# Vision tower on one core: the final projection and its inverse transform, rearranged

**Profile.** One profiled execution on the slowest core, in us unless ns is written; L12 is line 12 of the kernel. 1 busy time (PEld: TensorE's weight loads), 2 busy tenths in 40 slices (PEclk: granted clock), 3 DMA queues, 4 the chain that ended last, 5 costly groups with the idle time before them and its releaser, 6 DMA issues.

```text
span 1387.2 us, 40498 instructions
## 1 busy us (share of the span) xinstructions
PE 1151.9 (83%) x18183; PEld 660.6 (48%) x18183; DVE 856.4 (62%) x1033; ACT 552.5 (40%) x808; POOL 367.1 (26%) x525
## 2 busy tenths in 40 slices
PE   3659899999969879998996988998899777964696
PEld 3434555555534445555553445555455452323552
DVE  6546567777747566666664856665666561068664
ACT  2136444444446434444443644433344471100150
POOL 6394142021326340202122632220202251100000
PEclk9779799999989998999998999999999998976788
DMA  6269999798427999999962789999997176931001
GB/s 160 58 186 227 249 318 223 184 229 192 115 87 189 237 322 346 323 348 324 338 191 54 204 211 362 349 325 336 299 324 243 21 267 226 406 113 37 2 0 31
DMA packets 154711, 300.29 MB, mean 216 GB/s; under 512 B 32552, under 2 KB 98488, under 8 KB 137604
## 3 DMA queue, kind: packets, MB, share of 16 engines
q1 hardware_dynamic: 131418, 251.63, 59.9%
q0 software_dynamic: 20864, 45.32, 11.5%
q10 hardware_dynamic: 2256, 0.75, 0.2%
HBM read 147.86 MB, written 128.48 MB: 199 GB/s over the span
## 4 chain that ended last, share of the span: by engine, by line
PE 58%; DMA 13%; DVE 10%; ACT 5%; issue 5%; POOL 4%; SPq 3%; ACTq 0%; DVEq 0%; POOLq 0%
PE ps L1615 14%; PE ps L1654 12%; PE ps L1689 7%; PE ps L1677 7%; PE ps L1640 3%; PE ps L1578 3%; POOL arena L1249 2%; PE ps L1542 2%; DMA arena<-arena 2%; DMA inputs<-maps 2%; DMA maps<-arena 2%; DMA arena<-maps 2%; ACT arena L1426 1%; PE ps L1528 1%; PE ps L624 1%
## 5 line engine op out<-in xcount | busy, mean ns | idle before, releaser
L1094 POOL DMA_DIRECT2D arena<-arena x207 | 121.2, 593 | 556.2 <-ACT arena L1443 553.6
L1654 PEld LDWEIGHTS ps<-arena 48*128 48x128 f32 x3072 | 190.4, 197 | 90.4 <-issue 88.1
L1654 PE MATMUL ps<-arena 48*128 48x128 f32 x3072 | 210.9, 288 | 8.9 <-issue 7.3
L1426 ACT ACTIVATE arena<-ps,arena 128x1024 f32<-128x1024 f32 x96 | 112.3, 1202 | 226.9 <-PE ps L1654 202.0
L1435 ACT ACTIVATE ps<-ps 128x1024 f32<-128x1024 f32 x144 | 145.5, 1011 | 107.0 <-PE ps L1615 106.9
L2066 DVE STREAM_TRANSPOSE arena<-ps 128x1024 f32<-128x1024 f32 x96 | 177.1, 1928 | 2.2 <-PE ps L1677 2.2
L1615 PE MATMUL ps<-arena 32*32 32x512 f32 x2944 | 158.9, 639 | 10.8 <-DMA arena<-maps 7.9
L1677 PE MATMUL ps<-arena 32*32 32x512 f32 x3072 | 152.9, 608 | 6.0 <-DVE arena L2053 3.4
L2053 DVE STREAM_TRANSPOSE arena<-arena 128x2048 f32<-128x2048 f32 x64 | 144.2, 2285 | 22.1 <-issue 13.6
L1689 PE MATMUL ps<-arena 128*64 128x96 f32 x2304 | 125.6, 261 | 31.4 <-DVE arena L2066 28.1
L1689 PEld LDWEIGHTS ps<-arena 128*64 128x64 f32 x2304 | 106.2, 144 | 87.7 <-issue 49.6
(11 more groups left out here) (314 smaller groups left out, 1374.5 us busy)
## 6 DMA issues: line engine op xcount, KB each, us to landing
arena<-half_inverse SPq DMA_DIRECT2D x90, 384.0 KB, 10.8
half_inverse<-arena SPq DMA_DIRECT2D x120, 256.0 KB, 4.5
maps<-arena SPq DMA_DIRECT2D x112, 256.0 KB, 4.2
maps<-inputs SPq DMA_DIRECT2D x112, 256.0 KB, 11.4
arena<-maps SPq DMA_DIRECT2D x28, 1024.0 KB, 17.0
maps<-arena SPq DMA_DIRECT2D x28, 1024.0 KB, 11.5
inputs<-maps SPq DMA_DIRECT2D x28, 1024.0 KB, 15.3
arena<-in_mode_w POOLq DMA_DIRECT2D x48, 384.0 KB, 7.2
```

What stands on the lines that cost most here:

```text
L1094: eng.dma_start(dst, src).then_inc((modes_st[batch % 2], last_st, late_st)[part], 16)
L1426: nc.scalar.activation(half(h_out(l, q), h)[:, 1024 * pair:1024 * pair + 1024], ps[:, 2 * pair:2 * pair + 2, :].rearrange("p b n -> p (b n ...
L1654: last = nc.tensor.matmul(ps[:, b, at:at + 128], gtile[s][rows, 4 * b + 2 * h + n, :], iy[rows, :], start=False, stop=(i >= 2 and n == 1))
```

**Starting point.**

| | us |
|---|---|
| three runs | 1385.40, 1394.54, 1395.76 |
| median | 1394.54 |
| the profiled execution's own time | 1389.04 |
| its span in the profile | 1387.2 |
| TensorE, VectorE, ScalarE, GpSimd busy | 1151.9, 856.4, 552.5, 367.1 |
| chain that ended last: TensorE, DMA, VectorE | 58%, 13%, 10% of the span |

**Reference program.**

```python
for i in range(L):                                   # L = 4 layers, 12 modes along each axis
    x1 = _fourier_layer(v, W1, W2)                   # rfft2, complex product per mode, irfft2
    x2 = jnp.einsum('bcxy,cd->bdxy', v, w_w[i]) + w_b[i][None, :, None, None]
    v = x1 + x2
    v = (v - mean) * jax.lax.rsqrt(var + BN_EPS) * bn_g + bn_b      # cut: statistics over batch and x, y
    if i < L - 1:
        v = jax.nn.relu(v)
out = jnp.einsum('bcxy,cu->bxyu', v, q_w) + q_b      # to one channel: 64 images of 64x64
...
h = jnp.concatenate([cls, h], axis=1)                # 65 tokens of 64
h = h + attention(_layernorm(h))
h = h + mixture_of_experts(_layernorm(h))
```

**Patch.** Three things. The projection of a quad writes four column tiles of 32 (by g % 2 and h) and two banks per image half c, where it wrote two column tiles and four banks; so `last_inverse` has two turns for four, ScalarE copies two banks of 128 partitions per half, and each half is stored in four transfers for two. The half inverse goes from `x_last` to `g_last` on the chip, in 12 transfers per side, one per ky, on GpSimd's and ScalarE's queues; `line_d` is gone. The maps for slots 2, 3 and 6 are loaded from the end of the third pass on. Besides, the x inverse comes after k = 5 in the loop for 3, the first y inverse after k = 10 for 9, and the class token's roots stay between ScalarE's copies of the two halves while the first half's come behind both.

```diff
-    line_d = dram("projected_half", [KY, 2, 4, 16, BATCH])
...
         def store_lines(eng, c):
-            for h in range(2):
-                rows = slice(64 * h + 32 * c, 64 * h + 32 * c + 32)
-                eng.dma_start(tok_d[32 * c:32 * c + 32, h:8:2, :], lines[rows].rearrange("p (g n) -> p g n", g=4))\
+            for r in range(4):
+                eng.dma_start(tok_d[32 * c:32 * c + 32, r:8:4, :],
+                              lines[32 * r:32 * r + 32, 1024 * c:1024 * c + 1024].rearrange("p (g n) -> p g n", g=2))\
                    .then_inc(line_st[c], 16)
...
-        EARLY = 9
+        EARLY = 10
...
+        def line_of(c, g, h):
+            at = 32 * (2 * (g % 2) + h)
+            return slice(at, at + 32), 2 * c + g // 2
...
         def last_tile(eng, t):
-            for r in range(4):
-                eng.dma_start(g_last[64 * t + r:64 * t + 4 * KY:4], line_d[:, t, r]).then_inc(gl_in[t], 16)
+            eng.wait_ge(xl_ev, 1)
+            for ky in range(KY):
+                row, at = 64 * t + 4 * ky, 64 * (KYH * (ky % 2) + ky // 2)
+                eng.dma_start(g_last[row:row + 4].rearrange("r g b -> r (g b)").rearrange("r (g b) -> r g b", g=16),
+                              x_last[64 * t:64 * t + 64, at:at + 64]).then_inc(gl_in[t], 16)
...
                 layer_pass(l)
+                if l == PASSES - 1:
+                    for s in range(2):
+                        sp.wait_ge(map_st[s], stores(PASSES, 0))
+                    for k in range(KEPT, 4):
+                        for pair in range(2):
+                            sp.wait_ge(a_full[pair], set_of(l, "out", QUADS - 4 + k, 1) + 1)
+                        stream_load(k)
+                    sp.wait_ge(y_full, QUADS * PASSES)
+                    stream_load(4)
                 sp.wait_ge(xs_ev, 2 * QUADS * (l + 1))
                 place_part(sp, l, LAST, 2, 2, 1)
-            for s in range(2):
-                sp.wait_ge(map_st[s], stores(PASSES, 0))
-            for pair in range(2):
-                sp.wait_ge(a_full[pair], PER_PASS * PASSES)
-            stream_load(2)
-            stream_load(3)
-            sp.wait_ge(x2_ev, mode_of(LAYERS - 1, 6) + 1)
-            stream_load(4)
             sp.wait_ge(x2_full, mode_of(LAYERS - 1, KY - 1) + 1)
             stream_load(5)
             stream_load(6)
...
-            pool.wait_ge(xl_ev, 1)
-            for e in range(2):
-                pool.dma_start(line_d.rearrange("(y e) t r g b -> e (t r g) y b", e=2)[e],
-                               x_last[:, 384 * e:384 * e + 384].rearrange("p (y b) -> p y b", b=BATCH))\
-                    .then_inc(xl_st, 16)
-            pool.wait_ge(xl_st, 32)
             last_tile(pool, 0)
-            pool.wait_ge(bank_ev, 8)
+            pool.wait_ge(bank_ev, 2)
             store_lines(pool, 0)
...
-            act.wait_ge(xl_st, 32)
             last_tile(act, 1)
             act.wait_ge(q_read, 2)
-            for g in range(4):
-                act.wait_ge(bank_full, g + 1)
-                for rows in (slice(0, 32), slice(64, 96)):
-                    nc.scalar.activation(lines[rows, 512 * g:512 * g + 512], ps[rows, g, :], ACT.Identity,
-                                         bias=qbias[rows]).then_inc(bank_ev, 1)
-            for i in range(4):
+            for c in range(2):
+                act.wait_ge(bank_full, c + 1)
+                for b in (2 * c, 2 * c + 1):
+                    nc.scalar.activation(lines[:, 512 * b:512 * b + 512], ps[:, b, :], ACT.Identity, bias=qbias)\
+                        .then_inc(bank_ev, 1)
+                if c == 0:
+                    for i in range(2):
+                        first_root(act, i)
+            for i in range(2, 4):
                 first_root(act, i)
-            act.wait_ge(line_st[0], 32)
-            for g in range(4):
-                act.wait_ge(bank_full, g + 5)
-                nc.scalar.activation(lines[:, 512 * g:512 * g + 512], ps[:, g, :], ACT.Identity, bias=qbias)\
-                    .then_inc(bank_ev, 1)
             scalar_tokens(act)
...
             def last_inverse(c):
-                for i, turn in enumerate(TURNS):
-                    if i >= 2:
-                        pe.wait_ge(turn_done, 4 * QUADS * PASSES + 2 * c + i - 1)
+                for turn in range(2):
+                    if turn:
+                        pe.wait_ge(turn_done, 4 * QUADS * PASSES + c + 1)
                     for n in range(2):
-                        for half_x, g in turn:
-                            rows = slice(64 * half_x, 64 * half_x + 48)
-                            at = 256 * n + 128 * half_x
+                        for low in range(2):
                             for h in range(2):
-                                b = 64 * h + 32 * c
-                                last = nc.tensor.matmul(ps[b:b + 32, g, at:at + 128],
-                                                        g_last[rows, 4 * g + 2 * h + n, 32 * c:32 * c + 32],
-                                                        iy[rows, :], start=False, stop=(i >= 2 and n == 1))
-                    last.then_inc(bank_full if i >= 2 else turn_done, 2 if i >= 2 else 1)
+                                for half_x in range(2):
+                                    g = 2 * ((turn + half_x) % 2) + low
+                                    rows = slice(64 * half_x, 64 * half_x + 48)
+                                    at = 256 * n + 128 * half_x
+                                    line, b = line_of(c, g, h)
+                                    last = nc.tensor.matmul(ps[line, b, at:at + 128],
+                                                            g_last[rows, 4 * g + 2 * h + n, 32 * c:32 * c + 32],
+                                                            iy[rows, :], start=False, stop=(turn == 1 and n == 1))
+                    last.then_inc(bank_full if turn else turn_done, 1)
...
-                        b = 64 * h + 32 * (q // 8)
-                        last = nc.tensor.matmul(ps[b:b + 32, g, :], placed[:, 60 - 4 * (q % 8):92 - 4 * (q % 8)],
+                        rows, b = line_of(q // 8, g, h)
+                        last = nc.tensor.matmul(ps[rows, b, :], placed[:, 60 - 4 * (q % 8):92 - 4 * (q % 8)],
                                                 stream[slot(k)][:, at:at + 512], start=(k % 8 == 0), stop=False)
                 last.then_inc(fin_full, 1)
-                if k == 3:
+                if k == 5:
                     pe.wait_ge(kl_in, 64)
```

More of the change, by code:

```diff
@@ L242, in tower_kernel @@
         stats = take(12 * QUADS)
-        gtile = [t.rearrange("p (x n) -> p x n", x=16) for t in (take(2048), *xhalf[0:2])]
+        last_scratch = take(2048)
+        gtile = [t.rearrange("p (x n) -> p x n", x=16) for t in (last_scratch, *xhalf[0:2])]
         x_pair = [view(at, 4096).rearrange("p (e n) -> p e n", e=2)
@@ L287, in tower_kernel @@
         xl_real = sem("xl_real")
-        kl_in, xl_full, xl_ev, xl_st, gl_in = sem("kl_in"), sem("xl_full"), sem("xl_ev"), sem("xl_st"), sems("gl_in")
+        kl_in, xl_full, xl_ev, gl_in = sem("kl_in"), sem("xl_full"), sem("xl_ev"), sems("gl_in")
         stream_in, fin_full = sems("stream_in", 7), sem("fin_full")
@@ L521, in key_values @@
                 last.then_inc(job_full[k % 2], 1)
-            pe.wait_ge(bank_ev, 12)
+            pe.wait_ge(bank_ev, 4)
             pe.wait_ge(n1_ready, 1)
@@ L1201, in layer_pass, with stream_load @@
                         g_load(l, i + 3)
+            def stream_load(k):
+                sp.dma_start(stream[slot(k)], maps_d[PASSES - 1, CONSUMED[k]]).then_inc(stream_in[slot(k)], 16)
             for l in range(PASSES):
@@ L1205, in _ @@
                 layer_pass(l)
+                if l == PASSES - 1:
[7 more added lines that the diff above has]
+                    stream_load(4)
                 sp.wait_ge(xs_ev, 2 * QUADS * (l + 1))
                 place_part(sp, l, LAST, 2, 2, 1)
-            def stream_load(k):
-                sp.dma_start(stream[slot(k)], maps_d[PASSES - 1, CONSUMED[k]]).then_inc(stream_in[slot(k)], 16)
-            for s in range(2):
-                sp.wait_ge(map_st[s], stores(PASSES, 0))
-            for pair in range(2):
-                sp.wait_ge(a_full[pair], PER_PASS * PASSES)
-            stream_load(2)
-            stream_load(3)
-            sp.wait_ge(x2_ev, mode_of(LAYERS - 1, 6) + 1)
-            stream_load(4)
             sp.wait_ge(x2_full, mode_of(LAYERS - 1, KY - 1) + 1)
@@ L1231, in _ @@
             sp.wait_ge(fin_full, QUADS)
-            sp.wait_ge(bank_ev, 12)
+            sp.wait_ge(bank_ev, 4)
             store_lines(sp, 1)
-            sp.wait_ge(line_st[1], 32)
+            sp.wait_ge(line_st[1], 64)
             group_load(sp, 1)
@@ L1338, in _ @@
                                                                        b=BATCH)[m]).then_inc(kl_in, 16)
-            pool.wait_ge(xl_ev, 1)
-            for e in range(2):
```

(12 more changed lines are left out.)

**Effect.** The edit cost 0.61% of the run time.

| | before | after |
|---|---|---|
| median of 20 runs, us | 1387.05 | 1393.61 |
| ratio, 95% interval | | 1.0061 (1.0037 to 1.0085) |
| the profiled execution's own time, us | 1389.04 | 1394.24 |
| its span, us | 1387.2 | 1392.4 |
| first product of the fourth mix to the end, us | 272.7 | 277.3 |

The changed kernel is 0.6% slower. The last line of the table leaves out the part that the change does not touch: in the eleven profiles of this study that first part took from 1109.8 to 1119.5 us, although the programs do the same there up to the end of the third pass, and that scatter is larger than most effects looked for here.

What follows compares the result with a forecast made beforehand. From x inverse to first norms, a string of transfers, not TensorE, was taken as the bound. Savings 9 + 3.5 + 2 + 1, less 3 given back, made 12.5 us: 1382 from 1394.5, range 1370 to 1393 in 8 of 10 cases.

Steps and rivals of the forecast that it cites:

- the first term of the sum: From ScalarE's copy of the half inverse to the y inverse: about 13 us for 22, so 9 us saved.
- its case of about 1401 us: Strongest opposing case: early loads ahead of mode placement, roots delayed on ScalarE, 24 small transfers landing late; no own chance given.
- The other two costs of that case: Three early 2 MB loads precede mode placement on one queue; first half's roots wait behind second half's copies: 8 and 6 us.
- off the chain: Projection: four column tiles should halve a quad's 3.5 us, without shortening the chain, as maps arrive no faster.
- 3 us were to be given back: Tokens: two more issues per store, 0.5 us, and a token load of 4.62 us meeting the last maps, 2.5 us more.
- The copies out of PSUM and the y inverse: Eight copies of 5.60 us become two of full height, about 1.4, with the y inverse awaited whole: 3.5 us saved.
- The fourth mix, rid of the wait for weights: Loads 2 and 3 stop sharing DMA engines with fourth-mix weights; TensorE's 1.56 us wait and another behind go: 2 us saved.
- The end, with the second half copied earlier: After the y inverse: second half copied earlier, so attention's first products start sooner: 1 us saved.

**Why the prediction was wrong.**

The prediction was 1382 us (1370 to 1393), with 0.43 for faster by over 1%, 0.49 for no change within 1% and 0.08 for slower by over 1%. The kernel became 0.6% slower (1.0061, 1.0037 to 1.0085), 1393.61 us in the median for 1387.05: within 1%, which was held the likeliest, but away from the forecast of 0.9% faster.

The sum of 12.5 us saved was taken from 1394.5, the median of three runs; from the 1387.05 of twenty runs it gives 1374.5. So 1393.61 stands 0.6 us outside the stated range, but 19 us above what the sum says.

**The main cause** is the on-chip copy of the half inverse. Its 24 transfers, each of 64 pieces of 256 bytes, are sent while the projection's maps of 2 MB stand queued on the same DMA engines. GpSimd's twelve landed 5.3 to 15.5 us after their issue, by 1210.4 at the latest; the last of ScalarE's twelve landed at 1220.9, just behind the last map (1220.2). From the copy that makes the half inverse to the inverse that reads it 34.0 us went by; with the store and load through DRAM it had been 22.9. With the last five maps held back until the same copies had landed, the stretch took 10.7 us. Put alone into the kernel before, the on-chip copy cost 1.4% (1.0138, 1.0096 to 1.0179). With the store and load through DRAM back in the changed kernel, the profile shows 11.1 us less from the fourth mix to the end (277.3 to 266.2), and the ratio went from 1.0061 to 1.0022, some 5 us, with intervals that overlap. When the y inverse started, beside the landing of the last map:

| how the half inverse moves | first issue | y inverse | last map landed |
|---|---|---|---|
| through DRAM, 4 loads per side of 4 KB rows (kernel before) | 1193.2 | 1205.4 | 1222.3 |
| the same, with the rest of the change | 1197.1 | 1208.5 | 1215.4 |
| the same, and the maps held until the modes are stored | 1197.6 | 1209.5 | 1224.6 |
| on the chip, as changed | 1187.9 | 1221.1 | 1220.2 |
| on the chip, all 24 by GpSimd | 1187.0 | 1221.4 | 1220.5 |
| on the chip, in the kernel before | 1185.8 | 1226.6 | 1224.7 |
| DRAM, 12 loads of 256-byte pieces, 4 partitions | 1196.4 | 1215.1 | 1213.9 |
| DRAM, 12 loads of 256-byte pieces, 16 partitions | 1200.1 | 1220.3 | 1218.4 |
| DRAM, 4 loads of 256-byte pieces | 1204.3 | 1222.2 | 1221.7 |
| DRAM, 12 loads of 4 KB rows, 4 partitions | 1197.3 | 1216.7 | 1215.0 |

In the lower seven lines the y inverse follows the last map by 0.5 to 1.9 us, whenever the transfers were sent; in the upper three it is 7 to 17 us ahead of it.

**Why they waited** can be read from the packets. The view of DMA queues (packets, MB, share of 16 engines' time) counts them while maps are under way: q1 carries the maps, q0 GpSimd's transfers, q10 ScalarE's. First the 12 loads per side of 256-byte pieces to 16 partitions (1206 to 1208 us), then the on-chip copies as changed (1200 to 1206), then the 4 loads per side of 4 KB rows (the rest of the change kept, 1203 to 1205):

```profile
q1 hardware_dynamic: 46, 0.75, 96.9%
q0 software_dynamic: 47, 0.03, 4.6%
q10 hardware_dynamic: 47, 0.01, 2.4%
```

```profile
q1 hardware_dynamic: 122, 1.82, 95.5%
q0 software_dynamic: 121, 0.07, 4.9%
q10 hardware_dynamic: 27, 0.01, 0.5%
```

```profile
q1 hardware_dynamic: 41, 0.64, 85.8%
q10 hardware_dynamic: 28, 0.07, 9.0%
```

In the first, the three queues moved equal numbers of packets, though a map's packet holds 16 KB (0.75 MB in 46) and ScalarE's some 0.2 KB (0.01 MB in 47): they took turns packet by packet. In the second, ScalarE's queue got about a quarter of the maps' number, and in the third two thirds, as if the copies ran on 4 of the 16 engines and these loads on 12. So what counted here is how many packets a transfer brings to each of its engines.

An estimate from these counts: 46 map packets on 16 engines in 2 us make a turn of 0.7 us. The 816 packets of ScalarE's on-chip copies, on 4 engines, would need 204 turns or 140 us, so they are done only when the maps are. The 96 packets of its four loads of whole rows, on 12 engines, need 8 turns or 6 us. In between lie 60 turns (960 packets of 256-byte pieces on 16 engines), 68 (816 on 12) and 24 (96 packets of twelve loads of whole rows on 4); these last 17 us are about what the maps still lasted, 17.7 us from the first issue. GpSimd's queue moved 384 packets for its twelve copies and 768 for all 24, which on 16 engines is 24 and 48 turns, 17 and 33 us: hence its half was done by 1210.4, and all 24 only at 1221.3.

**The step that failed** is the first term of the sum: that twelve issues per queue would cost ScalarE 9 to 11 us and the last transfer land some 3 us behind, so 13 us for 22 from the end of ScalarE's copy, 9 us saved. It took 33, so 11 were lost. The pace of four issues and the landing of whole rows were taken over for transfers with many more packets, as if the queued maps did not matter: with the maps held back the term came out at 10 us, so it held without them. ScalarE's issues took 29.3 us with stalls of up to 10.96, but moving them was no cure: with all 24 issued by GpSimd within 14.7 us, the last copy landed as late (1.0087 of the kernel before). The prediction did name small transfers that land late under the stream, in its case of about 1401 us, but left them out of the sum. The other two costs of that case did not show: the fourth mix began after 6.70 us of idle TensorE, for 6.82 before, although three maps were loaded ahead of it, and the stretch from the first norms to the end did not grow (157.5 us for 158.7).

**Two terms were missing.** The projection in four column tiles did halve a quad's time (1.8 us for 3.5), and the prediction held that to be off the chain. But six quads done early free the slots early, the next maps are sent before the projected modes are stored, and that store took 6.88 us for 2.74. With these maps held until the modes were stored it was 2.77 us again. And TensorE, out of work 10.22 us ahead of the x inverse where it had been 1.05, ran it at a granted clock of 0.50: 5.94 us to the next copy for 3.20. With the maps held, 6.32 us out of work still went with an x inverse of 5.90. Together the two cost 6.8 us.

**One term had the wrong sign.** 3 us were to be given back in the tokens' store and load; that stretch fell by 5.6 us, from 15.6 to 10.1, since the y inverse came so late that no maps were left to meet. The store took 2.71 us for 9.05. With the half inverse through DRAM and the maps held until the modes were stored, the store met the maps and took 9.73 again. So luck made up a part of the loss.

**Two terms held, and one cannot be told.** The copies out of PSUM and the y inverse: 3.5 predicted, 3.7 measured (copies 5.60 to 1.26, the y inverse 0.6 longer as it is awaited whole). The fourth mix, rid of the wait for weights: 2 and 2.0; it took 39.0 and 39.2 us in the two kernels that load the maps late, and 37.0 to 37.7 in the nine that load them early. The end, with the second half copied earlier: 1 predicted, 1.25 measured; but the kernel before with the on-chip copy alone, which has no such earlier copy, took 155.0 us there, less than either (157.5 and 158.7), so this match may be luck.

**What stays open.** The engines that a transfer ran on are worked out from packet counts, not seen. The same counting fits the store of the half inverse into DRAM, in pieces of 256 bytes too, that got through in 8 to 11 us: on GpSimd's queue its 0.39 MB moved, in the kernel before, as some 128 packets, 8 for each of 16 engines. What is not explained is the total time. With the copy put back through DRAM, the profile from the fourth mix to the end was 6.5 us shorter than in the kernel before, but the total time was no less (1.0022, 0.9990 to 1.0055). And the two kernels that load 256-byte pieces in twelve transfers per side, where that part took 276.1 and 277.2 us, were no slower than this one with 266.2 (1.0029 and 1.0019). So in the total time the loss by the on-chip copy is shown where it was put alone into the kernel before; for the other kernels it rests on profiles of single executions. The stretch ahead of the fourth mix, alike in all kernels up to the end of the third pass, differed by 10 us between single profiles, and that may hide the rest; no run tells.

**What to carry to other kernels.**

A transfer that something waits for is priced by what is queued on the DMA engines when it is sent, and by the packets that it brings to each engine: here few transfers of 4 KB rows passed queued 2 MB loads in 11 to 12 us, while transfers of 256-byte pieces, or three times as many of whole rows, were done only with the last load. Saving a passage through DRAM gains nothing when the on-chip transfers that replace it queue behind a bulk stream; look for a time or an order in which the stream isn't there, and count what the delay of the stream costs. And an engine made faster off the critical path sends its next loads earlier: ask which waiting transfer these will meet.

**What the runs showed of the hardware.**

Queues that had packets waiting took turns packet by packet and not byte by byte: in 2 us the engines moved 46, 47 and 47 packets of the queues of SyncE (the maps), GpSimd and ScalarE, and 0.75, 0.03 and 0.01 MB.

The issue of a transfer can itself stall with maps queued: 12 issues of 64 pieces to 4 partitions each took 7.7 us on ScalarE's queue with the maps held back, 29.3 us with maps queued, and 38.8 us when put into the kernel before. With maps queued, 12 issues of as many pieces to 16 partitions each took 5.9 us, and 12 of whole rows to 4 partitions each 4.3 us. GpSimd's took 7.4 us for 12 and 14.7 us for 24 with maps queued, with no stall. So here the stalls went with the most packets per engine (204 by the count above, 60 and 24 without stalls), and without stalls, on GpSimd's queue, the last of 24 copies landed no sooner.

The packets of ScalarE's queue hint at how a transfer is spread. The view of DMA queues, from 1186 to 1225 us, with 12 loads of 64 pieces to 4 partitions each:

```profile
q10 hardware_dynamic: 816, 0.20, 3.4%
```

and with 12 of 64 pieces to 16 partitions each:

```profile
q10 hardware_dynamic: 960, 0.20, 3.2%
```

That is 68 and 80 per transfer: 64 pieces and 4 or 16 more. The Trainium skill, "DMA: Bandwidth & Descriptors", section "Why a DMA increments its semaphore by 16 and not by 1", says that a transfer runs on the largest number of engines, up to 16, that divides the slowest dimension on both of its sides, and that each of these posts its own increment; the counts here fit 4 and 16 engines. With the spread the stalls ended, but the 16-partition loads landed 20 us after their first issue all the same.
